# Projection chunks over two unit buffers, unread products on TensorE, and the first iteration's row maxima at other steps

## The diff under test

The projection's functions on ACT and DVE are taken apart, and the halves of chunk c - 1 are written after the projections of chunk c are read, with two buffers `unit`. The first four bank jobs stand behind the last chunk's projection on PE and behind `normalise_units(2)` on DVE. PE then runs ten products whose output nobody reads, into the last job's bank. The table load for Exp stands ahead of the last chunk's first halves. In iteration 0 the 18 maxima jobs stand at steps 6 to 29 (before: 4 to 22), and the neg_max job at step 31 (before: 26).

```diff
@@ -73,6 +73,7 @@
 COS_UNITS = sum(u[0] == COS for u in UNITS)
 MASKS = SEQ_TILES
 PROB_SLOTS = 4
+WARM_UP = 10
 LAST_OF_HALF = [n for n, u in enumerate(UNITS) if n + 1 == len(UNITS) or UNITS[n + 1][:2] != u[:2]]
 
 
@@ -110,6 +111,7 @@
 FIRST_JOBS = [("cos", 0, 0), ("cos", 0, 1), ("rope", 0, 0), ("rope", 0, 1)]
 EARLY_STEPS = (30, 32, 34, 35, 41, 42, 46, 48, 49, 51)
 MAX_STEPS = (8, 10, 12, 14, 16, 18, 19, 22)
+FIRST_MAX_STEPS = (6, 7, 9, 10, 12, 13, 15, 16, 18, 19, 20, 21, 22, 24, 25, 27, 28, 29)
 
 
 def jobs_of(it):
@@ -117,11 +119,12 @@
     more = it < ITERS - 1
     out = []
     if it == 0:
-        out += [(4 + n, ("max", 0, n)) for n in range(EARLY)]
-    out += [(step, ("max", it, EARLY + n)) for n, step in enumerate(MAX_STEPS)]
+        out += [(step, ("max", 0, n)) for n, step in enumerate(FIRST_MAX_STEPS)]
+    else:
+        out += [(step, ("max", it, EARLY + n)) for n, step in enumerate(MAX_STEPS)]
     if it:
         out += [(24, ("out", it - 1, 3))]
-    out += [(24, ("out", it, 0)), (26, ("neg_max", it, 0)), (37, ("out", it, 1)), (46, ("out", it, 2))]
+    out += [(24, ("out", it, 0)), (26 if it else 31, ("neg_max", it, 0)), (37, ("out", it, 1)), (46, ("out", it, 2))]
     if more:
         out += [(3, ("rope", it + 1, 0)), (4, ("rope", it + 1, 1)), (26, ("cos", it + 1, 0)), (28, ("cos", it + 1, 1))]
         out += [(step, ("max", it + 1, n)) for n, step in enumerate(EARLY_STEPS)]
@@ -224,7 +227,7 @@
         xn_stage = part(0, CHUNK)
         xn_t = part(512, CHUNK)
         squares = part(1024, CT * QK_COLS)
-        unit = part(2048, CT * QK_COLS)
+        units_of_chunk = [part(start, CT * QK_COLS) for start in (2048, 5248)]
         rope_in = part(3072, CT * ROPE_COLS)
         rope_a = part(3712, CT * ROPE_COLS)
         rope_b = part(4352, CT * ROPE_COLS)
@@ -540,11 +543,13 @@
                 act.wait_ge(xn_staged, CT * c + CT)
                 act.activation(xn[:, c * CHUNK:(c + 1) * CHUNK], xn_stage, ACT.Copy).then_inc(xn_saved, 1)
 
-            def project_chunk(c):
+            def copy_projections(c):
                 more = c < CHUNKS - 1
                 act.wait_ge(projected, c + 1)
-
-                act.wait_ge(second_halves, 2 * c)
+                if c >= 2:
+
+                    act.wait_ge(second_halves, 2 * (c - 1))
+                unit = units_of_chunk[c % 2]
                 act.activation(unit.rearrange("p (t n) -> p t n", t=CT), ps[:, 0:CT, 0:QK_COLS], ACT.Copy)\
                    .then_inc(q_and_k_copied, 1)
                 if more:
@@ -557,22 +562,33 @@
                 act.activation(squares, unit, ACT.Square).then_inc(squares_ready, 1)
                 if more:
                     save_xn(c + 1)
+
+            def root_norms(c):
                 act.wait_ge(norm_squares_ready, c + 1)
                 act.activation(norms, norms, ACT.Sqrt).then_inc(norms_ready, 1)
+
+            def write_first_halves(c):
                 cos_parts, rope_parts = halves_of(c)
                 act.wait_ge(units_normalised, c + 1)
-                act.activation(rounded(cos_parts[:, :, 0, :]), unit.rearrange("p (h d) -> p h d", d=HD), ACT.Copy)\
+                act.activation(rounded(cos_parts[:, :, 0, :]),
+                               units_of_chunk[c % 2].rearrange("p (h d) -> p h d", d=HD), ACT.Copy)\
                    .then_inc(first_halves, 1)
                 act.wait_ge(rope_steps, 4 * c + 4)
                 act.activation(rounded(rope_parts[:, :, 0, :]), rope_a.rearrange("p (h d) -> p h d", d=HD), ACT.Copy)\
                    .then_inc(first_halves, 1)
 
+
             copy_xt(0)
             save_xn(0)
-            for c in range(CHUNKS):
-                project_chunk(c)
-
+            copy_projections(0)
+            root_norms(0)
+            for c in range(1, CHUNKS):
+                copy_projections(c)
+                write_first_halves(c - 1)
+                root_norms(c)
             load_table(0, ACT.Exp)
+            write_first_halves(CHUNKS - 1)
+
             for n in range(ITERS * STEPS):
                 it = n // STEPS
                 number = it * UNITS_AN_ITERATION + UNIT_OF_STEP[n % STEPS]
@@ -662,7 +678,7 @@
                                       s_mean[:, t:t + 1], scales[:, 0, t:t + 1],
                                       ALU.subtract, ALU.mult).then_inc(xn_staged, 1)
 
-            def project_chunk(c):
+            def read_projections(c):
                 r1 = scales[:, 1, c * CT:(c + 1) * CT]
                 dve.wait_ge(q_and_k_copied, c + 1)
 
@@ -680,6 +696,8 @@
                 dve.wait_ge(squares_ready, c + 1)
                 dve.tensor_reduce(norms, squares.rearrange("p (h d) -> p h d", d=HD), AX.X, ALU.add)\
                    .then_inc(norm_squares_ready, 1)
+
+            def normalise_units(c):
                 dve.wait_ge(norms_ready, c + 1)
                 dve.tensor_scalar(norms, norms, NORM_EPS, None, ALU.max).then_inc(dve_steps_proj, 1)
                 dve.wait_ge(dve_steps_proj, 3 * c + 1)
@@ -688,14 +706,17 @@
                 inv_q = inv_norms.rearrange("p (g w h) -> p g w h", w=2, h=GROUP)[:, :, 0, :]
                 dve.tensor_scalar(inv_q, inv_q, g_col[:, :], None, ALU.mult).then_inc(dve_steps_proj, 1)
                 dve.wait_ge(dve_steps_proj, 3 * c + 3)
-                unit_h = unit.rearrange("p (h d) -> p h d", d=HD)
+                unit_h = units_of_chunk[c % 2].rearrange("p (h d) -> p h d", d=HD)
                 dve.tensor_tensor(unit_h, unit_h, inv_norms.unsqueeze(2).to_broadcast([P, CT * QK_HEADS, HD]),
                                   ALU.mult).then_inc(units_normalised, 1)
                 if c + 2 < CHUNKS:
                     dve.wait_ge(xn_saved, c + 2)
                     dve.wait_ge(xt_in_psum, c + 2)
                     stage_xn(c + 2)
+
+            def write_second_halves(c):
                 cos_parts, rope_parts = halves_of(c)
+                unit_h = units_of_chunk[c % 2].rearrange("p (h d) -> p h d", d=HD)
                 dve.wait_ge(first_halves, 2 * c + 1)
                 dve.tensor_tensor(rounded(cos_parts[:, :, 1, :]), unit_h, cos_parts[:, :, 0, :], ALU.subtract)\
                    .then_inc(second_halves, 1)
@@ -818,11 +839,16 @@
             dve.wait_ge(xn_saved, 1)
             dve.wait_ge(xt_in_psum, 1)
             stage_xn(1)
-            for c in range(CHUNKS):
-                project_chunk(c)
-                if c == 1:
+            read_projections(0)
+            normalise_units(0)
+            for c in range(1, CHUNKS):
+                read_projections(c)
+                write_second_halves(c - 1)
+                normalise_units(c)
+                if c == 2:
                     for n in range(len(FIRST_JOBS)):
                         empty_banks(n)
+            write_second_halves(CHUNKS - 1)
             dve.wait_ge(buffers_cleared, 9)
             for n in range(END + 1):
                 for job in JOBS_AT.get(n, []):
@@ -1055,13 +1081,17 @@
             pe.wait_ge(weights_scaled, 3)
             for c in range(CHUNKS):
                 project_chunk(c)
-                if c == 2:
-                    pe.wait_ge(second_halves, 4)
-                    for n in range(len(FIRST_JOBS)):
-                        fill_banks(n)
-                    pe.wait_ge(aux_read, len(FIRST_JOBS) - 1)
                 if c < CHUNKS - 1:
                     transpose_xn(c + 1)
+
+            pe.wait_ge(second_halves, 4)
+            for n in range(len(FIRST_JOBS)):
+                fill_banks(n)
+
+            pe.wait_ge(aux_read, len(FIRST_JOBS))
+            for _ in range(WARM_UP):
+                pe.matmul(ps[:, FILL_BANK[len(FIRST_JOBS) - 1], 0:QK_COLS + ROPE_COLS], ident[:, :], w_qk[:, :],
+                          start=True, stop=True)
             pe.wait_ge(cos_shift_rows_laid, 16 * 8)
             pe.wait_ge(rows_cleared, 8)
             pe.wait_ge(second_halves, 2 * CHUNKS)
```

## The computation

```python
xn = layernorm(x)
q, k, v = heads16(xn @ Wq.T), heads16(xn @ Wk.T), heads16(xn @ Wv.T)
cos_branch = softmax(g_scale * l2norm(q) @ l2norm(k).T) @ v
a = xn + causal_attention(rope(rmsnorm(xn, g1) @ wq), rope(rmsnorm(xn, g1) @ wk), rmsnorm(xn, g1) @ wv) @ wo
ffn_branch = a + moe(rmsnorm(a, g2), gate, w1, w2, w3)      # top 2 of 4 experts, hidden 384
out = x + cos_branch + ffn_branch
```

## Baseline

| what | before |
|---|---|
| median of 3 | 706.77 us (706.39 to 707.95) |
| profiled execution, its own time | 705.19 us |
| its span | 703.5 us |
| PE busy | 620.3 us (88%) |
| ACT busy | 461.6 us (66%) |
| DVE busy | 367.0 us (52%) |
| mean granted TensorE clock | 0.966 |
| chain that ended last, by engine | PE 78%, DVE 14%, ACT 5%, issue 2% |

### Its profile

One profiled execution on the slowest core, in us unless ns is written; L12 is line 12 of the kernel. 1 busy time (PEld: TensorE's weight loads), 2 busy tenths in 40 slices (PEclk: granted clock), 3 DMA queues, 4 the chain that ended last, 5 costly groups with the idle time before them and its releaser, 6 DMA issues.

```text
span 703.5 us, 11087 instructions
## 1 busy us (share of the span) xinstructions
PE 620.3 (88%) x4068; PEld 272.4 (39%) x4068; DVE 367.0 (52%) x1042; ACT 461.6 (66%) x520; POOL 103.9 (15%) x245
## 2 busy tenths in 40 slices
PE   0661789999999999999999999999998689999996
PEld 0331223333333333333333333333333445556654
DVE  6577565555547465555555654655521534344333
ACT  1344548888889888888888888988988342222221
POOL 8245000210210210030021021021002200000000
PEclk9976779999999999999999999999999889999999
DMA  3015100320311302123332030221000000000000
GB/s 84 4 17 88 31 16 16 48 41 7 62 16 31 54 9 47 28 36 76 114 54 35 13 62 11 36 46 18 1 3 1 1 0 1 15 1 16 0 16 15
DMA packets 19189, 20.61 MB, mean 29 GB/s; under 512 B 8128, under 2 KB 15552, under 8 KB 19136
## 3 DMA queue, kind: packets, MB, share of 16 engines
q1 hardware_dynamic: 16736, 19.62, 15.9%
q10 hardware_dynamic: 2400, 0.30, 0.3%
HBM read 3.84 MB, written 1.05 MB: 7 GB/s over the span
## 4 chain that ended last, share of the span: by engine, by line
PE 78%; DVE 14%; ACT 5%; issue 2%; DMA 1%; SPq 0%; POOL 0%; DVEq 0%; ACTq 0%
PE ps L1050 27%; PE ps L1031 19%; PE ps L982 6%; PE ps L1127 6%; PE ps L1113 5%; PE ps L1114 5%; PE ps L1011 3%; DVE neg_piece L719 2%; DVE masked_scores L715 2%; PE ps L1005 2%; ACT probs L583 2%; DVE out_t L795 2%; DMA x_tok<-in_x 1%; DVE probs L692 1%; DVE probs L681 1%
## 5 line engine op out<-in xcount | busy, mean ns | idle before, releaser
L583 ACT ACTIVATE probs<-ps 128x1024 f32<-128x1024 f32 (+2 forms) x416 | 395.5, 991 | 77.6 <-PE ps L1031 73.4
L715 DVE CUSTOM_DVE_ANT_0 masked_scores<-ps,mask_q 128x384 bf16<-128x384 f32 (+3 forms) x256 | 111.6, 488 | 75.8 <-PE ps L982 75.3
L1050 PE MATMUL ps<-probs,v_cos_pad 128*32 128x512 f32 x1024 | 139.0, 615 | 0.0
L1031 PE MATMUL ps<-q_cos_t,k_cos_t 64*128 64x512 f32 x512 | 124.2, 482 | 16.6 <-DVE parts_rope L703 14.7
L1031 PEld LDWEIGHTS ps<-q_cos_t,k_cos_t 64*128 64x128 f32 x512 | 48.8, 188 | 137.4 <-ACT probs L583 74.5
L502 POOL TENSOR_SCALAR_AFFINE_SELECT probs<-probs 128x512 f32<-128x512 f32 x64 | 40.3, 635 | 413.6 <-ACT probs L583 413.6
L719 DVE TENSOR_REDUCE neg_piece<-ps 128x1 f32<-128x512 f32 x128 | 82.2, 685 | 20.3 <-PE ps L982 20.3
L621 ACT ACTIVATE probs<-ps 128x512 f32<-128x512 f32 x48 | 28.5, 597 | 96.3 <-PE ps L1114 84.9
L982 PE MATMUL ps<-k_causal_t,q_causal_t 33*128 33x512 f32 (+3 forms) x384 | 65.3, 378 | 19.9 <-DVE neg_piece L719 10.6
L1050 PE MATMUL ps<-probs,v_causal_pad 128*32 128x512 f32 (+3 forms) x768 | 81.6, 498 | 0.3 <-POOL probs L502 0.3
L1031 PE MATMUL ps<-q_causal_t,k_causal_t 64*128 64x512 f32 (+3 forms) x384 | 73.2, 406 | 3.2 <-ACT probs L583 3.2
(11 more groups left out here) (129 smaller groups left out, 412.6 us busy)
## 6 DMA issues: line engine op xcount, KB each, us to landing
q_cos_t<-parts_t_cos SPq DMA_DIRECT2D x64, 64.0 KB
q_causal_t<-parts_t_rope SPq DMA_DIRECT2D x64, 64.0 KB
k_cos_t<-parts_t_cos SPq DMA_DIRECT2D x32, 64.0 KB
k_cos_t<-parts_t_cos SPq DMA_DIRECT2D x64, 32.0 KB
parts_cos<-in_w SPq DMA_DIRECT2D x2, 768.0 KB, 5.6
x_tok<-in_x SPq DMA_DIRECT2D x4, 256.0 KB, 4.4
k_causal_t<-parts_t_rope SPq DMA_DIRECT2D x16, 64.0 KB
k_causal_t<-parts_t_rope SPq DMA_DIRECT2D x32, 32.0 KB
```

The costliest lines, as they stand in the source:

```text
L583: act.activation(step_probs(n), step_scores(n), ACT.Exp).then_inc(probs_ready, 1)
L715: ins = dve.tensor_tensor_reduce(out=masked_scores[:, head % 2, at:at + keys], in0=scores, in1=mask_q[:, BANK - keys:BANK], scale=-1.0, sc ...
L1031: ins = pe.matmul(slot(n)[:, i, at:at + width], rounded(keys[:, j * P:(j + 1) * P]), rounded(queries[:, q0:q0 + width]), start=True, stop= ...
L1050: ins = pe.matmul(acc[32 * h:32 * h + 32, lo:], v, unit_probs(n)[:, h, lo:], start=j == 0, stop=True, skip_group_check=True)
```

## Measured

The kernel needs nearly the same time, 0.39% less.

| what | before | changed |
|---|---|---|
| median of 6 | 707.19 us (705.61 to 708.02) | 704.27 us (703.61 to 705.19) |
| ratio to before, 95% interval | | 0.9961 (0.9946 to 0.9977) |
| profiled execution, its own time | 705.19 us | 704.94 us |
| its span | 703.5 us | 703.2 us |
| mean granted TensorE clock of the span | 0.966 | 0.976 |

The kernel became 2.9 us faster by the medians. The profiled execution of before was one of its quickest, so the two traces differ by only 0.3 us in span; they tell where time moved, and the medians say how large the difference is.

A forecast was written before the change was run, and what follows sets the result against it. The change was to act up to step 32 of iteration 0, with PE the bound after that. Step 0's start (1.5 us earlier) and steps 0 to 31 put step 32 near 117 us, not 121.4: 4 us less, 702.8 us, range 699 to 706.5.

The forecast's parts named there:

- an earlier start of the first step: Iteration 0, step 0: bound by the queue laying out q and k, landing near 69 us; gains only some 1.5 us.
- shorter steps 0 to 31 of the first iteration: Iteration 0: 50.44 us before, some 10.8 us of it waste; step 32 begins near 117 us instead of 121.4.
- the moved row maxima: Iteration 0: with maxima spread, PE runs steps 6 to 30 nearly without gaps from 78 us, about 34 us.
- The new stall: Ahead of step 32: neg_max one step before its use; issues, copy and landing make about 5 us, one covered.
- SP's queue of 20 transfers: Ahead of step 0: parts copied at about 54.4 us, 20 issues take 12.9 us, end at about 67.3.
- the last second halves: Last projection chunk: interleaving shortens the chunks, so these halves are ready at about 66.5 us.
- no difference behind step 32: After step 32 of iteration 0 the kernel is bound by PE; no difference expected.
- its strongest rival: New stall drops the clock for some 10 us, DVE falls behind; 6 us given back, about 709 us; slower 0.08.
- a low clock ahead of the rope rows: Ten unread products run in PE's idle 14.6 us, cost nothing; the low clock avoided mostly lies before the rope wait.

## Review

### Why the prediction held, and which steps of it missed

The prediction was 702.8 us against a before of 706.77, 4 us less, from two terms: an earlier start of the first step, and shorter steps 0 to 31 of the first iteration. Measured were 2.9 us (707.19 to 704.27 us, ratio 0.9961, interval 0.9946 to 0.9977). Of the two terms the first came to nothing and the second had its size, 2.0 us of the 2.4 forecast; a loss of 1.3 us behind step 32 was not in the sum. So the traces account for 0.7 us, and that the medians differ by 2.9 is in part luck, as told below. The main cause is the one it named, the moved row maxima: with them alone the kernel had ratio 0.9977 (0.9956 to 0.9998), and with all of the change but them 1.0057 (1.003 to 1.0083), which is slower than before. With the maxima moved a little closer together, and nothing else of the change, it was 0.9918 (0.9897 to 0.9939).

- **What the moved maxima do.** Packed behind step 4, they made PE wait for DVE's reductions (7.3 us in all, and PE was busy 8.8 of 12.8 us from 79.4 us on). Behind that stretch, in the profiled execution, TensorE's granted clock was 0.50, the lower of its two levels (1.2 of 2.4 GHz), for 10.3 us. With the maxima spread, PE was busy 11.7 of those 12.8 us and the clock stayed at 1.00. The same 256 products of steps 0 to 31 took 39.85 us of PE and not 43.58. These 3.7 us are what the change gains there. The idle time of PE in those steps grew from 6.9 to 8.6 us, so 2.0 us were left at step 32. That the clock falls because of the waits was not isolated: only the order in time is shown. With the maxima packed into steps 6 to 25 PE was busy 7.3 of 10.3 us from 92.2 us on both with and without the interleaving, and the clock fell in the profiled execution with it (0.65 over 102.5 to 115 us) and not in that without it (1.00). The Trainium skill, "TensorE: Matmul & The Clock Gate", section "What's actually happening", says that the gate follows how busy the array has been recently and that its phase varies between runs. These traces agree: 0.50 came behind the waits, and the two executions with 7.3 us of work in that stretch differ in the clock.
- **The new stall was foreseen and had its size.** neg_max moved to one step ahead of its use. The prediction said 5 us of latency with one covered; PE waited 4.1 us. With the maxima packed a little tighter and neg_max at step 27 the wait was gone and the ratio was 0.9915 (0.9888 to 0.9942) in place of 0.9961. In the kernel without the rest of the change the same move took it from 0.9977 to 0.9918. So the stall, with what follows it, costs 3 to 4 us, as much as the change gained or more.
- **Missed: an earlier start, 1.5 us.** Step 0 started at 70.98 us and not at 69, where it had been 70.92. The prediction had the right limit (SP's queue of 20 transfers, 12.9 us, behind bank jobs that were moved back) but let it begin at 54.4 us, and SP's first issue came at 56.1. It also had the last second halves ready at 66.5 us; they were ready at 68.9, 1.8 us earlier than before, and that was lost in the queue. With four of the transfers issued by ACT the time from first issue to step 0 fell from 14.9 to 13.0 us, and step 0 then followed the second halves by 0.2 us. Where the 1.7 us come from by which the bank jobs were later than forecast isn't shown; in the chain that leads to them the interleaving added about as much, as DVE's scalings of a chunk ran beside POOL's products and took 2.87 us and not 1.11.
- **Right: steps 0 to 31.** 48 us were forecast (69 to 117 us), 48.46 measured (50.44 before).
- **Missed: no difference behind step 32.** Steps 32 to 51 took 23.03 us and not 21.77, at a mean clock of 0.93 and not 1.00, right behind the new stall. They took 23.0 us in all four traces with the stall and 21.7 to 21.8 in the two with neg_max at step 27. The prediction named such a fall of the clock as its strongest rival, for some 10 us and with 6 us given back; it came, and cost 1.3 us. In the two profiled executions the gain at the start of iteration 1 is therefore only 0.7 us (142.47 against 143.13 us).
- **Why the medians show more than the traces.** The profiled execution of before (705.19 us) lies below its median, 707.19. Over 44 executions of before in all, those with a mean clock of 0.970 or 0.971 took 703.9 to 704.0 us (3 of them), those with 0.966 a median of 706.1 (19), with 0.961 of 708.0 (11), with 0.957 of 710.4 (4); the order isn't strict, as four with 0.963 took 705.3 to 705.7. All six of the changed kernel took 703.6 to 705.2. So the changed kernel takes what the kernel before took in its few executions with the highest clock. That fits a change whose gain is fewer stretches of low clock, and whose other gain goes into the stall, but no trace of a slower execution of before is there to show it, and that the total came near the forecast owes something to this spread. Part of the spread has nothing to do with the change: the part behind the iterations took 154.2 to 157.2 us over eight profiled kernels, with the same products at a mean clock of 0.99 to 0.97.
- **The ten unread products do nothing for the time.** Without them the kernel took 704.33 us (ratio 0.9968, 0.9945 to 0.999). The prediction had them avoid a low clock ahead of the rope rows. They ended at 64.8 us, 6.2 us ahead of step 0, and the clock had fallen again when step 0 came: PE's first 28 instructions from there took 7.6 us with them and 7.5 without.
- **The interleaved projection is worth nothing here, and costs where the maxima stay.** With the maxima at steps 6 to 25 the ratio was 0.9918 without the interleaving and 0.9915 with it. With the maxima at their old steps it cost about 4 us: the rope rows landed 9 us later, PE waited 1.7 us for them at step 4, and the clock stayed low to 86 us instead of 79.4.

### What to carry to other kernels

When a stage is shortened, ask what the next one really waits for: here twenty transfers of about 0.65 us each in one queue, started by a job that the shortening had moved back, took the whole 1.8 us. Work spread evenly between an engine's other work is worth more than its waits show where the granted clock falls behind a stretch of waits; but leave the last result the latency of its transfers (here 5 us) ahead of its use. Work that is to keep the clock up has to come close to the work that needs it: unread products that ended 6.2 us ahead of step 0 left its first four score products at 1.22 us, and where they ended 4.3 us ahead, in the kernel with four transfers issued by ACT, these took 0.73 us. Whether products that reach up to step 0 would shorten the kernel was not tried.

### What the runs showed of the hardware

**DVE and POOL slow each other.** DVE's four scalings of a chunk took 1.11 us alone and 2.87 us beside POOL's products. One of them took 1.69 us and not 0.33; it ended 0.1 us behind a product of POOL. POOL's two sine products took 2.39 us beside a DVE product of two tensors, and 1.41 us in the kernel before. The changed kernel, 31 to 45 us, the slow scaling once more by itself:

```profile
31.15 1.11 DVE L677 TENSOR_SCALAR probs<-x_tok,s_mean,scales 128x128 f32<-128x128 f32 x4
...
41.87 2.87 DVE L677 TENSOR_SCALAR probs<-x_tok,s_mean,scales 128x128 f32<-128x128 f32 x4
42.54 1.69 DVE L677 TENSOR_SCALAR probs<-x_tok,s_mean,scales 128x128 f32<-128x128 f32 x1
```

```profile
40.14 2.39 POOL L469 TENSOR_TENSOR probs<-probs,sin_t 128x320 f32<-128x320 f32 x2
42.61 1.53 POOL L473 TENSOR_TENSOR probs<-probs 128x640 f32<-128x640 f32 x1
```

The Trainium skill, "SBUF — State Buffer", section "SBUF: two separate sides", says that the two engines share a pair of ports, which, for some of DVE's instructions, the one that starts first holds for the whole of its instruction; the trace agrees with the 1.69 us. Before the change POOL had ended ahead of this work of DVE in that chunk, and it took 1.11 us: an interleaving that fills one engine's gaps can lengthen another's work.

**The mean granted clock is no measure of the gain.** The ten products raised it (0.976 to 0.978 in all executions of the changed kernel, 0.963 to 0.973 without them) and left the time as it was, since they raise it where nothing of use runs.
